# GpSimd's adjacency mask in a graph-attention layer: comparison and product in one operation instead of two

## The chip, the cores and the metric

The kernel runs on all 8 cores of one Trainium2 chip. Each core has its own engines: TensorE (PE, matrix products, with its weight loads shown as PEld), VectorE (DVE), ScalarE (ACT), GpSimd (POOL) and SyncE (SP, which here only issues transfers). The time is the device time of the slowest core in microseconds (us); several runs are made and their median is given.

## The reference

A graph-attention layer over N = 8192 nodes with 256 features, 8 heads of 32 channels, and a dense 8192 x 8192 adjacency matrix of edge weights, most of them zero. Cut to what matters:

```python
h = jnp.maximum(_layernorm(x, axis=-1), 0.0)
hh = (h @ W.T).reshape(n, H, D)
s_src = jnp.einsum('nhd,hd->nh', hh, a_src)
s_dst = jnp.einsum('nhd,hd->nh', hh, a_dst)
attn = s_src[:, None, :] + s_dst[None, :, :]
attn = attn + adj_matrix[:, :, None] * We[:, 0] + be
mask = (adj_matrix > 0)[:, :, None]
attn = jnp.where(mask, attn, -jnp.inf)
attn = jax.nn.leaky_relu(attn, 0.2)
attn = jax.nn.softmax(attn, axis=1)
h_out = jnp.einsum('ijh,jhd->ihd', attn, hh).reshape(n, H * D)
out = x + h_out + h @ Wr.T + br
```

What the change touches is the mask: where an edge weight is not above zero, that pair of nodes must drop out of the softmax.

## The kernel before, in words

Each core owns 1024 output nodes (`OWN`), in two blocks of 512 (`NIB`, `IB`). The kernel has two stretches.

The first stretch runs over all 64 tiles of 128 nodes (`T`). PE projects a tile, ACT copies it out, DVE gathers its logits, and after every 4 tiles (a batch b of `NB` = 16) ACT takes an exponential (`weight(b)`, line 638) and GpSimd multiplies the batch with it (`weigh(b)`, lines 532 and 536). SP stores the weighted batch to `table_dram`. The weighted batch lies in a ring of two, so `weigh(b)` waits for the store of batch b - 2 (`hs_stored`). Just before `weigh(15)` GpSimd makes one reduction across partitions (`spread_ends`, line 541).

The second stretch goes over pairs of source tiles. A pair is a unit u (64 of them over both blocks), two units are a quad q (32 of them, `NQUAD`). For each unit and each of the 8 heads PE makes the scores' rank-27 part in PSUM (line 1192), DVE combines it with a table (`score`, line 980, one instruction of 128 x 1024), ACT takes the exponential in place (line 689), and PE multiplies the weights with the nodes' features (line 1210) and with the sums' columns (line 1213). The units are interleaved by a slot number, 8u + 2m + u mod 2 for head m: unit u starts while the second half of unit u - 1 is under way.

GpSimd makes DVE's tables, one quad at a time, in `tables(q, step)`. It reads the raw adjacency tiles of the quad (`raw`, a ring of two, loaded by SP) and writes `tbl` (a ring of two, with a `down` and an `up` half). `pen`, the mask, has one buffer: it holds 2^100 (`BIG`) where the edge weight is not above zero, and 0 elsewhere. The steps:

- step 0 (line 500): compare `raw` with zero, write 1.0 or 0.0 to `pen`. It waits for the tiles and for the end of the quad before (`tables_ready`).
- step 1 (line 503): multiply `pen` by `BIG`, in place.
- step 2 (line 511): `up` = 5 x `raw`. From q = 2 on it waits until DVE has read the last row of unit 2q - 3 (`e_ready`), which is what frees the buffer in `tbl`.
- step 3 (line 514): `down` = `pen` - `raw`.
- step 4 (line 517): `up` = `up` + `pen`, then `tables_ready` goes up by one. DVE waits for that ahead of the first row of each unit; SP waits for it before it loads the tiles of quad q + 2.

The steps' order on GpSimd is the order of the code. In the first stretch the five steps of quad 0 and two of quad 1 are laid behind chosen batches (`TABLES_AT` = 4, 5, 6, 8, 9, 11, 13): step 0 of quad 1 comes after `weigh(11)`, its step 1 after `weigh(13)`. From the end of the first stretch on the steps of each quad follow each other. After quad 18 GpSimd also does its share of the first block's result (`finish`, lines 562 to 571).

Of the kernel before, what the change touches and what calls it, by code (L numbers as in the profile page):

```python
# [7 lines left out]
ALU = mybir.AluOpType  # L8
# [28 lines left out]
BIG = 2.0 ** 100  # L37
# [51 lines left out]
def gat_layer(nc, x, adj_t, W, We, be, a_src, a_dst, br, W_t, Wr_t, out):  # L89
    ctx = ExitStack()  # L90
    with ctx:
# [3 lines left out]
        def sem(name):  # L95
            return ctx.enter_context(nc.semaphore(name))
# [172 lines left out]
        pen_step = sem("pen_step")  # L269
# [50 lines left out]
        def all_hp_stored(eng):  # L320
            for s in range(HP_RING):
                eng.wait_ge(hp_stored[s], 16 * len(range(s, NB, HP_RING)))
# [153 lines left out]
        def _(gp):  # L476
# [12 lines left out]
            def tables(q, step):  # L489

                pair = raw[:, q % 2].rearrange("p (u t) i -> p u (t i)", u=2)
                pens = pen[:, :, :].rearrange("p (u t) i -> p u (t i)", u=2)
                down, up = tbl[:, q % 2, :, 0, :], tbl[:, q % 2, :, 1, :]
                if step == 0:
                    gp.wait_ge(adj_here[q % 2], 16 * (q // 2 + 1))
                    if q:
                        gp.wait_ge(tables_ready, q)
                    else:
                        gp.wait_ge(rs_stored, 16)
                    gp.tensor_scalar(pens, pair, 0.0, None, ALU.is_le).then_inc(pen_step, 1)  # L500
                elif step == 1:
                    gp.wait_ge(pen_step, 3 * q + 1)
                    gp.tensor_scalar(pens, pens, BIG, 0.0, ALU.mult, ALU.add).then_inc(pen_step, 1)  # L503
                elif step == 2:
                    if q >= 2:
                        gp.wait_ge(e_ready, OP[(2 * q - 3, H - 1)] + 1)
                    elif q == 1:
                        all_hp_stored(gp)
                        gp.wait_ge(weighted, 2 * NB)
                        gp.wait_ge(rest_ready, T)  # L510
                    gp.tensor_scalar(up, pair, 1.0 + KAPPA, 0.0, ALU.mult, ALU.add).then_inc(pen_step, 1)  # L511
                elif step == 3:
                    gp.wait_ge(pen_step, 3 * q + 2)
                    gp.tensor_tensor(down, pens, pair, ALU.subtract)  # L514
                else:
                    gp.wait_ge(pen_step, 3 * q + 3)
                    gp.tensor_tensor(up, up, pens, ALU.add).then_inc(tables_ready, 1)  # L517

            def with_residual(t):
# [29 lines left out]
            for b in range(NB):  # L549
                weigh(b)  # L550
                if b in TABLES_AT:
                    tables(*divmod(TABLES_AT.index(b), 5))
                if b == NB - 2:
                    spread_ends()
# [18 lines left out]
            for q in range(1, NQUAD):  # L573
                for step in range(len(TABLES_AT) - 5 if q == 1 else 0, 5):
                    tables(q, step)
                if q % (UB // 2) == 2 and q > UB // 2:
                    finish(q // (UB // 2) - 1)
# [726 lines left out]
```

## Time and profile before

| what | value |
|---|---|
| median of 3 runs | 849.08 us |
| the runs | 847.7, 849.08, 849.89 us |
| span of the profiled execution, slowest core (core 5) | 846.0 us |
| spans of the 8 cores | 838.7 to 846.0 us |
| PE busy | 791.2 us, 94% |
| DVE busy | 736.3 us, 87% |
| ACT busy | 716.7 us, 85% |
| GpSimd busy | 634.7 us, 75% |

The device time of the profiled execution is not listed beside its span; the span goes from the first to the last instruction of a core, and the runs' median lies 3.1 us above the longest span. The first stretch ends at about 138 us on core 5, and the second fills the rest. A busy share is a mean over both: which engine sets the pace of a stretch is read from that stretch's rows, further down.

### The profile page before, as it was taken

How to read it: one execution, taken by the hardware profiler on the slowest of the kernel's cores; microseconds unless marked ns; L12 is line 12 of the kernel's file. 1: busy time of each engine (PE TensorE's matmuls, PEld its weight loads, DVE VectorE, ACT ScalarE, POOL GpSimd, SP SyncE). 2: the span in 40 equal slices, each digit the busy share in tenths (PEclk: the TensorE clock that was granted, in tenths of full speed). 3: DMA queues.
4: the chain of work that ended last, by engine and by line, in shares of the span. 5: the costliest groups of instructions: out<-in, count | busy, mean ns of one | idle time of the engine just before them, and what ended most of it. 6: DMA issues, size and time to landing. Idle time of an engine off the chain costs nothing.

```text
span 845.9 us, 14328 instructions; the slowest of 8 cores (838.7 to 846.0 us)
## 1 busy us (share of the span) xinstructions
PE 791.2 (94%) x5629; PEld 200.2 (24%) x5633; DVE 736.3 (87%) x954; ACT 716.7 (85%) x866; POOL 634.7 (75%) x224
## 2 busy tenths in 40 slices
PE   5884887999999999999999998999999999999995
PEld 3662663211111111111111111111111111111111
DVE  5787898789999999999999988899999999999982
ACT  3573775689999999999999997899999999999982
POOL 3135683798888888888888888688888888888701
PEclk7997899899999999999999998899999999999998
DMA  6999588322222222222222223222222222222000
GB/s 200 291 213 220 171 211 180 109 77 77 78 77 78 77 78 77 77 78 78 77 77 78 78 78 105 86 78 77 77 78 78 77 77 77 78 79 79 27 1 29
DMA packets 76106, 83.45 MB, mean 99 GB/s; under 512 B 14208, under 2 KB 59264, under 8 KB 76032
## 3 DMA queue, kind: packets, MB, share of 16 engines
q1 hardware_dynamic: 76032, 82.47, 33.6%
q8 instruction: 46, 0.75, 0.4%
q14 instruction: 28, 0.23, 0.1%
HBM read 62.37 MB, written 20.09 MB: 97 GB/s over the span
## 4 chain that ended last, share of the span: by engine, by line
PE 76%; DVE 8%; DMA 7%; issue 3%; POOL 3%; ACT 2%; SPq 1%; DVEq 0%; ACTq 0%; POOLq 0%
PE num L1210 29%; PE den_bank L1213 28%; PE v L1192 18%; DMA ps<-in_x_dram 2%; DMA plain_dram<-tbl 2%; DVE logits L820 2%; DMA raw<-in_adj_dram 1%; DMA table_dram<-stage 1%; DVE ps L980 1%; DVE ps L749 1%; DVE g_log L837 1%; POOL pen L500 1%; DVE q_mid L883 1%; POOL tbl L514 1%; POOL tbl L517 1%
## 5 line engine op out<-in xcount | busy, mean ns | idle before, releaser
L980 DVE SCALAR_TENSOR_TENSOR ps<-v,tbl 128x1024 f32<-128x1024 f32 (+1 forms) x583 | 618.0, 1091 | 64.4 <-POOL tbl L517 28.3
L689 ACT ACTIVATE ps<-ps,shift 128x1024 f32<-128x1024 f32 x512 | 571.8, 1145 | 56.4 <-DVE ps L980 40.6
L1210 PE MATMUL num<-ps,table 128*32 128x512 f32 x2048 | 274.4, 609 | 0.5 <-ACT ps L689 0.3
L1213 PE MATMUL den_bank<-ps,table 128*2 128x512 f32 x2048 | 267.1, 595 | 0.0
L1192 PE MATMUL v<-drow,sel 27*128 27x512 bf16 x1024 | 202.5, 388 | 7.5 <-DVE ps L980 4.5
L500 POOL TENSOR_SCALAR pen<-raw 128x2048 f32<-128x2048 f32 x32 | 171.7, 5365 | 8.1 <-POOL tbl L517 4.5
L1192 PEld LDWEIGHTS v<-drow,sel 27*128 27x128 bf16 x1024 | 48.9, 91 | 442.9 <-DVE ps L980 230.9
L514 POOL TENSOR_TENSOR tbl<-pen,raw 128x2048 f32<-128x2048 f32 x32 | 146.7, 4585 | 2.5
L517 POOL TENSOR_TENSOR tbl<-tbl,pen 128x2048 f32<-128x2048 f32 x32 | 146.6, 4583 | 0.0
L511 POOL TENSOR_SCALAR tbl<-raw 128x2048 f32<-128x2048 f32 x32 | 60.9, 1902 | 72.3 <-DVE ps L980 71.9
L1139 PE MATMUL v<-ps 128*128 128x272 f32 x256 | 77.4, 429 | 19.3 <-ACT ps L624 15.9
L683 ACT ACTIVATE v<-raw 128x512 f32<-128x512 f32 x128 | 70.4, 582 | 4.0 <-DVE ps L980 3.5
L532 POOL TENSOR_TENSOR stage<-tbl,g_all 128x1024 f32<-128x1024 f32 x16 | 30.7, 1920 | 53.5 <-ACT g_all L638 23.7
L503 POOL TENSOR_SCALAR pen<-pen 128x2048 f32<-128x2048 f32 x32 | 60.9, 1902 | 2.7
L1210 PEld LDWEIGHTS num<-ps,table 128*32 128x32 f32 x2048 | 40.8, 108 | 60.1 <-issue 52.9
L1139 PEld LDWEIGHTS v<-ps 128*128 128x128 f32 x256 | 47.8, 207 | 29.0 <-ACT ps L624 18.8
L617 ACT ACTIVATE ps<-ps 128x256 f32<-128x256 f32 x64 | 38.4, 603 | 9.7 <-DVE ps L765 9.7
L820 DVE COPY logits<-tbl 128x16 f32<-128x16 f32 x64 | 31.3, 555 | 14.1 <-ACT tbl L634 11.1
L1213 PEld LDWEIGHTS den_bank<-ps,table 128*2 128x2 f32 x2048 | 27.9, 82 | 60.9 <-issue 60.9
L634 ACT ACTIVATE tbl<-v 128x272 f32<-128x272 f32 x64 | 25.3, 396 | 19.7 <-PE v L1143 9.1
L1110 PE MATMUL num<-eye,ps 128*128 128x128 f32 x128 | 26.3, 290 | 12.8 <-ACT ps L617 8.0
L749 DVE BATCH_NORM_STATS2 ps<-ps 128x6 f32<-128x256 f32 x64 | 23.5, 412 | 8.6 <-DMA ps<-in_x_dram 8.6
(124 smaller groups left out, 207.2 us busy)
## 6 DMA issues: line engine op xcount, KB each, us to landing
raw<-in_adj_dram SPq DMA_DIRECT2D x32, 1024.0 KB, 5.6
table<-table_dram SPq DMA_DIRECT2D x64, 268.0 KB
table_dram<-stage SPq DMA_DIRECT2D x16, 536.0 KB, 5.8
plain_dram<-tbl SPq DMA_DIRECT2D x16, 512.0 KB, 5.9
ps<-in_x_dram SPq DMA_DIRECT2D x3, 2048.0 KB, 21.0
sel<-col_dram SPq DMA_DIRECT2D x128, 6.0 KB
ps<-in_x_dram SPq DMA_DIRECT2D x1, 1024.0 KB, 13.2
resid_dram<-pen SPq DMA_DIRECT2D x1, 1024.0 KB, 13.4
```

The costliest lines, as they stand in the source:

```text
L500: gp.tensor_scalar(pens, pair, 0.0, None, ALU.is_le).then_inc(pen_step, 1)
L503: gp.tensor_scalar(pens, pens, BIG, 0.0, ALU.mult, ALU.add).then_inc(pen_step, 1)
L511: gp.tensor_scalar(up, pair, 1.0 + KAPPA, 0.0, ALU.mult, ALU.add).then_inc(pen_step, 1)
L514: gp.tensor_tensor(down, pens, pair, ALU.subtract)
L517: gp.tensor_tensor(up, up, pens, ALU.add).then_inc(tables_ready, 1)
L683: nc.scalar.activation(V[u % 2][:, j * IB:(j + 1) * IB], raw[:, q % 2, u % 2 * 2 + j, :], ACT.Copy, scale=KAPPA).then_inc(injected, 1)
L689: nc.scalar.activation(two, two, ACT.Exp, bias=shift[:, m:m + 1], scale=scales[m]).then_inc(p_ready, 1)
L980: ins = v.scalar_tensor_tensor(ps[:, u % PS_RING, m, lo:hi, :].rearrange("p t i -> p (t i)"), V[u % 2][:, cols], 0.0, tbl[:, u // 2 % 2, u ...
L1139: ins = mm(projA[t % 2][:, 0:C + 2 * H], hnT[:, t % 4, c, :], wall[:, c, 0:C + 2 * H], start=(c == 0), stop=(c == CK - 1))
L1192: ins = mm(V[u % 2][:, j * IB:(j + 1) * IB], sel[rows, s, m, :], drow[rows, ib, :], start=False, stop=False, skip_group_check=True)
L1210: ins = mm(NUM[part][g * D:(g + 1) * D, :], table[:, s, j, m * D:(m + 1) * D], ps[:, u % PS_RING, m, j, :], start=False, stop=False, skip_ ...
L1213: ins = mm(DEN[g * D:g * D + 2, :], table[:, s, j, C + 3 * g + part:C + 3 * g + part + 2], ps[:, u % PS_RING, m, j, :], start=False, stop= ...
```

## The change

The comparison takes the product with it as its second operator; step 1 becomes empty. Each quad now counts two steps in `pen_step` instead of three, and the two waits on it are renumbered.

```diff
-                    gp.tensor_scalar(pens, pair, 0.0, None, ALU.is_le).then_inc(pen_step, 1)
+                    gp.tensor_scalar(pens, pair, 0.0, BIG, ALU.is_le, ALU.mult).then_inc(pen_step, 1)
                 elif step == 1:
-                    gp.wait_ge(pen_step, 3 * q + 1)
-                    gp.tensor_scalar(pens, pens, BIG, 0.0, ALU.mult, ALU.add).then_inc(pen_step, 1)
+                    pass
                 elif step == 2:
                     if q >= 2:
                         gp.wait_ge(e_ready, OP[(2 * q - 3, H - 1)] + 1)
@@
                     gp.tensor_scalar(up, pair, 1.0 + KAPPA, 0.0, ALU.mult, ALU.add).then_inc(pen_step, 1)
                 elif step == 3:
-                    gp.wait_ge(pen_step, 3 * q + 2)
+                    gp.wait_ge(pen_step, 2 * q + 1)
                     gp.tensor_tensor(down, pens, pair, ALU.subtract)
                 else:
-                    gp.wait_ge(pen_step, 3 * q + 3)
+                    gp.wait_ge(pen_step, 2 * q + 2)
                     gp.tensor_tensor(up, up, pens, ALU.add).then_inc(tables_ready, 1)
```

The instructions of the other engines stand in the same order in both kernels; GpSimd has 252 before and 220 after. In the changed kernel every line behind 503 has a number lower by one.

On GpSimd, in the second stretch, two quads of the kernel before (line 500 is step 0, 503 step 1, 511 step 2, 514 step 3, 517 step 4):

```order
L500 TENSOR_SCALAR pen<-raw 128x2048 [waits tables_ready,adj_here0]
L503 TENSOR_SCALAR pen<-pen 128x2048 [waits pen_step]
L511 TENSOR_SCALAR tbl<-raw 128x2x1024 [waits e_ready]
L514 TENSOR_TENSOR tbl<-pen,raw 128x2x1024 [waits pen_step]
L517 TENSOR_TENSOR tbl<-tbl,pen 128x2x1024 [waits pen_step]
L500 TENSOR_SCALAR pen<-raw 128x2048 [waits tables_ready,adj_here1]
```

The same place in the changed kernel:

```order
L500 TENSOR_SCALAR pen<-raw 128x2048 [waits tables_ready,adj_here0]
L510 TENSOR_SCALAR tbl<-raw 128x2x1024 [waits e_ready]
L513 TENSOR_TENSOR tbl<-pen,raw 128x2x1024 [waits pen_step]
L516 TENSOR_TENSOR tbl<-tbl,pen 128x2x1024 [waits pen_step]
L500 TENSOR_SCALAR pen<-raw 128x2048 [waits tables_ready,adj_here1]
```

One instruction and its wait are gone from between the mask and step 2, which waits for DVE.

On GpSimd, at the end of the first stretch of the kernel before, from the mask of quad 1 to its last step (532 and 536 are `weigh`, here of batches 12 to 15; 541 is the reduction across partitions):

```order
L500 TENSOR_SCALAR pen<-raw 128x2048 [waits tables_ready,adj_here1]
L532 TENSOR_TENSOR stage<-tbl,g_all 128x4x256 [waits hs_stored0,hp_ready,g_ready]
L536 COPY stage<-g_all 128x4x4x2
L532 TENSOR_TENSOR stage<-tbl,g_all 128x4x256 [waits hs_stored1,hp_ready,g_ready]
L536 COPY stage<-g_all 128x4x4x2
L503 TENSOR_SCALAR pen<-pen 128x2048 [waits pen_step]
L532 TENSOR_TENSOR stage<-tbl,g_all 128x4x256 [waits hs_stored0,hp_ready,g_ready]
L536 COPY stage<-g_all 128x4x4x2
L541 ISA
L541 ISA ends_all<-ends 128x32 [waits smax_ready]
L532 ISA
L532 TENSOR_TENSOR stage<-tbl,g_all 128x4x256 [waits hs_stored1,hp_ready,g_ready]
```

The same place in the changed kernel:

```order
L500 TENSOR_SCALAR pen<-raw 128x2048 [waits tables_ready,adj_here1]
L531 TENSOR_TENSOR stage<-tbl,g_all 128x4x256 [waits hs_stored0,hp_ready,g_ready]
L535 COPY stage<-g_all 128x4x4x2
L531 TENSOR_TENSOR stage<-tbl,g_all 128x4x256 [waits hs_stored1,hp_ready,g_ready]
L535 COPY stage<-g_all 128x4x4x2
L531 TENSOR_TENSOR stage<-tbl,g_all 128x4x256 [waits hs_stored0,hp_ready,g_ready]
L535 COPY stage<-g_all 128x4x4x2
L540 ISA
L540 ISA ends_all<-ends 128x32 [waits smax_ready]
L531 ISA
L531 TENSOR_TENSOR stage<-tbl,g_all 128x4x256 [waits hs_stored1,hp_ready,g_ready]
```

The product is gone from between `weigh(13)` and `weigh(14)`; the comparison, with the product in it, stays ahead of `weigh(12)`.

## Rows read from the trace of the kernel before

**Rows 1.** Page, chain of work that ended last, shares by engine.
```profile
PE 76%; DVE 8%; DMA 7%; issue 3%; POOL 3%; ACT 2%; SPq 1%; DVEq 0%; ACTq 0%; POOLq 0%
```

**Rows 2.** Busy time by stretch: PE, PEld, DVE, ACT, POOL (instructions), PE clock, DMA share, GB/s.
```profile
540.00:800.00 260.00, 260.00 (x2000) 44.96 (x1992) 240.16 (x225) 246.42 (x251) 229.02 (x63) 1.00 0.24 77
```

**Rows 3.** GpSimd's timeline, one quad: start us, us, engine, line, op, [idle before].
```profile
549.79 5.36 POOL L500 TENSOR_SCALAR pen<-raw 128x2048 f32<-128x2048 f32 x1 [0.16 <-POOL tbl L517]
555.24 1.90 POOL L503 TENSOR_SCALAR pen<-pen 128x2048 f32<-128x2048 f32 x1
559.37 1.90 POOL L511 TENSOR_SCALAR tbl<-raw 128x2048 f32<-128x2048 f32 x1 [2.23 <-DVE ps L980]
561.35 4.58 POOL L514 TENSOR_TENSOR tbl<-pen,raw 128x2048 f32<-128x2048 f32 x1
565.90 4.57 POOL L517 TENSOR_TENSOR tbl<-tbl,pen 128x2048 f32<-128x2048 f32 x1
570.63 5.36 POOL L500 TENSOR_SCALAR pen<-raw 128x2048 f32<-128x2048 f32 x1 [0.16 <-POOL tbl L517]
...
580.22 1.90 POOL L511 TENSOR_SCALAR tbl<-raw 128x2048 f32<-128x2048 f32 x1 [2.25 <-DVE ps L980]
```

**Rows 4.** DVE's timeline around the same quad, and DVE's waits.
```profile
570.51 19.99 DVE L980 SCALAR_TENSOR_TENSOR ps<-v,tbl 128x1024 f32<-128x1024 f32 x18 [0.86 <-POOL tbl L517]
...
DVE ps L980 <- POOL tbl L517: 31.2, 30, 6.6
```

**Rows 5.** GpSimd by line and form: count, busy us, mean ns, idle before.
```profile
L500 POOL TENSOR_SCALAR pen<-raw 128x2048 f32<-128x2048 f32 x32 | 171.6, 5362 | 5.4 <-POOL tbl L517 4.5 <-DMA raw<-in_adj_dram 1.0
...
L503 POOL TENSOR_SCALAR pen<-pen 128x2048 f32<-128x2048 f32 x32 | 60.8, 1899 | 2.6
L511 POOL TENSOR_SCALAR tbl<-raw 128x2048 f32<-128x2048 f32 x32 | 60.8, 1899 | 74.6 <-DVE ps L980 74.2 <-POOL stage L536 0.3
...
L563 POOL TENSOR_SCALAR inrange<-rsum 128x32 f32<-128x32 f32 x2 | 0.6, 296 | 0.2
```

**Rows 6.** GpSimd's timeline, end of the first stretch.
```profile
119.47 5.36 POOL L500 TENSOR_SCALAR pen<-raw 128x2048 f32<-128x2048 f32 x1
124.80 1.91 POOL L532 TENSOR_TENSOR stage<-tbl,g_all 128x1024 f32<-128x1024 f32 x1
...
128.05 1.91 POOL L532 TENSOR_TENSOR stage<-tbl,g_all 128x1024 f32<-128x1024 f32 x1 [1.18 <-ACT g_all L638]
...
130.20 1.90 POOL L503 TENSOR_SCALAR pen<-pen 128x2048 f32<-128x2048 f32 x1
133.20 1.91 POOL L532 TENSOR_TENSOR stage<-tbl,g_all 128x1024 f32<-128x1024 f32 x1 [1.10 <-DMA table_dram<-stage]
...
141.38 0.45 POOL L541 PARTITION_ALL_REDUCE ends_all<-ends  x1 [6.11 <-issue]
150.27 1.91 POOL L532 TENSOR_TENSOR stage<-tbl,g_all 128x1024 f32<-128x1024 f32 x1 [8.44 <-issue]
...
159.11 4.49 POOL L517 TENSOR_TENSOR tbl<-tbl,pen 128x2048 f32<-128x2048 f32 x1
164.56 5.41 POOL L500 TENSOR_SCALAR pen<-raw 128x2048 f32<-128x2048 f32 x1 [0.97 <-DMA raw<-in_adj_dram]
...
176.33 1.90 POOL L511 TENSOR_SCALAR tbl<-raw 128x2048 f32<-128x2048 f32 x1 [4.38 <-DVE ps L980]
```

**Rows 7.** DVE's and ACT's timelines at the same place.
```profile
137.28 0.16 DVE L937 TENSOR_TENSOR ends<-highest,be_all 128x8 f32<-128x8 f32 x1
...
163.74 3.49 DVE L980 SCALAR_TENSOR_TENSOR ps<-v,tbl 128x1024 f32<-128x1024 f32 x3 [6.60 <-POOL tbl L517]
...
132.40 0.23 ACT L638 ACTIVATE g_all<-g_log 128x32 f32<-128x32 f32 x1
```

**Rows 8.** GpSimd's timeline, earlier: the mask of quad 0.
```profile
81.19 1.90 POOL L503 TENSOR_SCALAR pen<-pen 128x2048 f32<-128x2048 f32 x1
86.72 1.91 POOL L532 TENSOR_TENSOR stage<-tbl,g_all 128x1024 f32<-128x1024 f32 x1 [3.63 <-ACT g_all L638]
```

## The prediction, made before the changed kernel was run

> **What bounds the kernel now.** I read the chain of waits first: PE holds 76% of it and GpSimd 3% [rows 1]. The busy times by stretch say the same of the second stretch: over 260 us of it PE is busy for all 260, at a granted clock of 1.00, which is the 2.4 GHz level, while DVE is busy for 240 and GpSimd for 229 [rows 2]. So PE sets the pace there. GpSimd's timeline gives that pace per quad: line 511 starts at 559.37 and again at 580.22, so a quad lasts 20.85 us [rows 3].
>
> Then I read what ends each wait inside a quad. GpSimd finishes the comparison and the product, stands idle for 2.23 us until DVE frees the table buffer, and only then runs lines 511, 514 and 517 [rows 3]. The way from line 511 to the next comparison is 570.63 - 559.37 = 11.26 us. DVE in turn waits about 0.86 us for line 517 in each quad, 31.2 us over 30 waits, of which 6.6 is a single one [rows 4]. These two waits form a ring (DVE frees, GpSimd fills, DVE goes on), and the mask is not in it: lines 500 and 503 lie in the time ahead of the release. DVE's wait in turn costs PE nothing, by PE's 260 of 260.
>
> At the seam of the two stretches it is otherwise. After weigh(14) GpSimd stands for 6.11 us before the reduction and for 8.44 after it, with nothing in the profile to wait for [rows 6]; then it runs weigh(15) and quad 1's three table steps, and DVE has been idle for 6.60 us when they are done [rows 7]. The reduction's input from DVE was written by 137.44 [rows 7], 3.9 us ahead of its start at 141.38, so it is weigh(14)'s end, and not DVE, from which the reduction is timed. Here GpSimd's own order is the path.
>
> The Trainium skill ("GPSIMD Engine Reference", section on instruction dispatch) says that the first call to a freshly loaded GpSimd routine pays a code load of about 6 us that no instruction shows. By that rule the trace agrees, with its 6.11 us.
>
> **The change part by part.** Removed: 32 products of 1899 ns [rows 5], with the step between starts 559.37 - 2.23 - 555.24 = 1.90 us and 0.09 of handover before it, about 1.98 us each, 63 us of GpSimd's time in all. Of them 29 stand in quads 3 to 31, ahead of an idle time of 2.2 us or more that DVE's release ends; there the idle becomes 2.23 + 1.98 = 4.2 us and nothing starts earlier [rows 3]. Quad 2's product is followed by 4.38 us of idle time with the same releaser [rows 6]. Quad 1's stands ahead of weigh(14), which waited 1.10 us for the store of batch 12; that store doesn't move, so the wait becomes 3.1 us [rows 6]. Quad 0's is followed by 3.63 us of waiting for ACT [rows 8]. So the removal is worth 0 on the path in all 32 places. Nothing new is late next, since the releasers stay as they are. The renumbered waits ask for the mask before line 514 and for step 2 before line 517, as before; SP's loads hang on line 517, which does not move.
>
> Changed: 32 comparisons get a second operator. Call the new duration c; it is 5.36 us with one operator. The trace doesn't show this pair on a large tile, so I bound it. From below: the same shape with two arithmetic operators takes 1.90 us (lines 503 and 511) [rows 5]. From above: a second pass as slow as the comparison, 2 x 5.36 = 10.72 us. In between lies the comparison plus a whole product, 5.36 + 1.90 = 7.26. I take c = 5.36. The reason: lines 503 and 511 do two operators at 1899/2048 = 0.93 ns per element, so two operators as such fit into a pass nearly three times faster than line 500's 2.62 ns; what is slow is the comparison. It is slow on small tiles too only by its length: 296 ns on 32 elements [rows 5] gives (5362 - 296)/2016 = 2.51 ns per element and some 216 ns fixed. A product that fits beside it costs nothing. This is the weakest step, and both ends go into the range.
>
> What c does, by place:
> - Quads 3 to 31: line 500 starts at 549.79 and line 511 at 559.37, so without the product there is room for c = 9.58 - 0.08 = 9.5 us before line 511 is late [rows 3]. Up to there the cost is 0; beyond it GpSimd becomes the pace, with c + 0.08 + 11.26 us per quad.
> - Quad 2: the room is 176.33 - 164.56 = 11.8 us [rows 6]; cost 0.
> - Quad 1: weigh(12) starts at 124.80, the moment the comparison ends, without idle time. Its end lets the store of batch 12 go, and weigh(14) waits for that store [rows 6]. Each us by which c is longer delays weigh(14), the reduction, weigh(15), the tables and DVE, so costs c - 5.36, once.
> - Quad 0: 3.63 us of idle time and the freed 1.98 cover c up to about 10.9 at the first wait that follows [rows 8]; cost 0.
>
> The sum against the profiled execution: 846.0 (span) - 0 (32 products) + 0 (c = 5.36) = 846.0 us. The median of the runs lies 3.1 us above that span, so 849.1 for the median; I say 849.0.
>
> **The rivals.**
> *A, the forecast:* c within about 1 us of 5.36. 849.0 us; its own range 847 to 851.5, which is mostly how runs scatter (847.7 to 849.89).
>
> *B, the product adds to the comparison:* c between 6.4 and 9.5. Only quad 1's place pays: at 7.26 it is +1.9, 851.0 us; at 9.5 it is +4.1, 853.2. For it: GpSimd works per element in program steps, as the 0.93 and 2.62 ns for one shape show. Against it: the 0.93 ns row holds two operators.
>
> *C, slower, GpSimd becomes the pace:* c above 9.5. Its mechanism is that a pair with a comparison goes as two slow passes. At c = 10.72 a quad lasts 10.72 + 0.08 + 11.26 = 22.06 us against 20.85, so +1.21 in some 28 of the 29 quads = +34, and +5.4 at quad 1, minus about 1 us of give between DVE and PE: +38, 887 us. It decides from c = 9.5 on, with some 28 us for each us of c. For it: nothing in the trace shows a comparison followed by anything cheap, and the room is only 4.1 us on 5.36. Against it: the second operator would have to cost over twice a whole product of its own, loads and stores in it.
>
> *D, the pair runs as fast as lines 503 and 511:* c = 1.90, so 3.5 us less per mask. In the quads that only lengthens the idle time before line 511, to about 7.7 us. At quad 1 the store of batch 12 goes earlier, but weigh(14) can't start before ACT's exponential of its batch, at 132.40 + 0.23, and some 0.1 to 0.3 of handover [rows 7], so 133.20 becomes about 132.7: -0.5 us, 848.5. It is within what can't be told from no change. Against it: the comparison alone takes 5.36.
>
> The Trainium skill ("GPSIMD Engine Reference", elementwise cycle accounting) puts a GpSimd loop body of up to two operations at 1.03 cycles per element. By its figures the pair would be an estimated 2048 x 1.03 / 1.2 GHz = 1.76 us and the time D's. Line 503 agrees with that rule, at 1.90 us; line 500, with its 5.36 for one operator, does not, and the measurement decides.
>
> That the change does not take place at all can be left out: the instruction order shows 32 fewer on GpSimd, all else being equal.
>
> **How the numbers follow.** A 0.47, B 0.18, C 0.27, D 0.08. Measurements of this kernel can tell about 0.3%, 2.5 us, from no change. Faster by more than that is in none of the cases; 0.04 stays for what I have overlooked, taken from A and D. Slower by more: all of C (0.27), and of B the part with c above 7.9 (0.09), and 0.01 of A: 0.37. The rest, 0.59, is no change. The range goes from 846.5, the lowest run and D's gain, to 888, to take in C at the bound of c; above it is what a pass slower than any row here would make. Cases on the one side of the forecast hold most of what is left, so the forecast's own range, 847 to 851.5, is the narrower statement.
>
> **What would show it right or wrong.** The duration of line 500 in the trace decides first: 5.36 is A, 7 to 9.5 is B, more is C, 1.9 is D. Right for the removal: the idle time before step 2 (line 510 then) grows from 2.2 to about 4.2 us, the quad stays at 20.85 us and PE busy for all of the stretch; GpSimd's busy time falls by 61 us. With a longer c that idle time shrinks by c - 5.36 from 4.2. Right for the seam: the reduction's start moves by c - 5.36 against the mask's start, with DVE's wait for the tables behind it. The forecast is wrong if PE waits in the second stretch, or if the quad's length changes though line 500 is under 9.5 us, which would mean that step 2's wait is not what sets the ring.

## The result and the profile after

| | before | changed |
|---|---|---|
| median of 20 runs | 848.08 us | 850.7 us |
| ratio, 95% interval | 1 | 1.0027 (1.0016 to 1.0038) |
| line 500, mean | 5.362 us | 7.089 us |
| GpSimd's product, line 503 | 1.899 us x 32 | gone |
| GpSimd busy | 634.7 us | 629.1 us |
| one quad of the second stretch | 20.85 us | 20.84 us |

The changed kernel is slower by 0.27%, some 2.3 us (1.4 to 3.2 by the interval). The forecast was 849.0, no change; the time lies in its range, but small as the rise is, the interval excludes no change. One of the 20 runs (872.04 us), in which the cores of one die showed a lower granted clock, is left out of the ratio, and so are such runs in the ratios further down.

First GpSimd by line and form in the changed kernel, slowest core (count, busy us, mean ns, idle before); it answers to [rows 5]:

```profile
L500 POOL TENSOR_SCALAR pen<-raw 128x2048 f32<-128x2048 f32 x32 | 226.8, 7089 | 8.4 <-POOL tbl L516 4.5 <-DMA raw<-in_adj_dram 3.7
...
L510 POOL TENSOR_SCALAR tbl<-raw 128x2048 f32<-128x2048 f32 x32 | 60.8, 1901 | 79.6 <-DVE ps L979 79.2 <-POOL stage L535 0.3
```

The second operator adds 1.73 us to the comparison. The removed product was 1.90, so the two hardly differ: per quad GpSimd saves 5.36 + 0.09 + 1.90 - 7.09 = 0.26 us. The timeline of one quad and the busy times of the long stretch answer to [rows 3] and [rows 2]:

```profile
575.83 7.08 POOL L500 TENSOR_SCALAR pen<-raw 128x2048 f32<-128x2048 f32 x1 [0.16 <-POOL tbl L516]
585.40 1.90 POOL L510 TENSOR_SCALAR tbl<-raw 128x2048 f32<-128x2048 f32 x1 [2.49 <-DVE ps L979]
...
596.67 7.09 POOL L500 TENSOR_SCALAR pen<-raw 128x2048 f32<-128x2048 f32 x1 [0.16 <-POOL tbl L516]
```

```profile
540.00:800.00 260.00, 260.00 (x2000) 44.99 (x1992) 240.77 (x225) 246.54 (x250) 223.44 (x50) 1.00 0.24 77
```

The idle time before step 2 (line 510 now) is 2.49 us for 2.23; a quad lasts 596.67 - 575.83 = 20.84 us, and PE is busy for all of the stretch at the 2.4 GHz level, as before. Nothing was lost here. So the loss is in the first stretch, and there DVE's timeline shows what the prediction had not looked for. The kernel before, around quad 1's mask (GpSimd runs it from 119.47 to 124.83, [rows 6]):

```profile
119.64 3.50 DVE L837 TENSOR_TENSOR g_log<-logits,be_all 128x32 f32<-128x32 f32 x1
123.18 0.19 DVE L840 TENSOR_TENSOR g_log<-g_log,w_kap 128x32 f32<-128x32 f32 x1
123.29 1.62 DVE L820 COPY logits<-tbl 128x16 f32<-128x16 f32 x4
...
130.34 1.80 DVE L837 TENSOR_TENSOR g_log<-logits,be_all 128x32 f32<-128x32 f32 x1
```

The changed kernel, same place, GpSimd's timeline:

```profile
122.43 7.09 POOL L500 TENSOR_SCALAR pen<-raw 128x2048 f32<-128x2048 f32 x1
```

and DVE's:

```profile
122.48 4.49 DVE L836 TENSOR_TENSOR g_log<-logits,be_all 128x32 f32<-128x32 f32 x1
127.00 0.19 DVE L839 TENSOR_TENSOR g_log<-g_log,w_kap 128x32 f32<-128x32 f32 x1
127.11 2.48 DVE L819 COPY logits<-tbl 128x16 f32<-128x16 f32 x4
129.65 1.91 DVE L836 TENSOR_TENSOR g_log<-logits,be_all 128x32 f32<-128x32 f32 x1
```

The two additions and products of 128 x 32 (836/837 and 839/840) are the same size; one takes 0.19 us, the other 3.50 us before and 4.49 us now. The trace lists no wait ahead of it: the instruction counts as begun and does not get on. The last copy of the group ends at 129.59, when the mask ends at 129.52. A large GpSimd instruction holds up DVE's small instructions, and a longer mask holds them longer.

Quad 0's mask shows what that does to ACT. In the kernel before, the mask and a copy of DVE's beside it, then ACT's next instruction that waits for DVE:

```profile
73.70 5.37 POOL L500 TENSOR_SCALAR pen<-raw 128x2048 f32<-128x2048 f32 x1
74.58 4.51 DVE L820 COPY logits<-tbl 128x16 f32<-128x16 f32 x1 [0.75 <-ACT tbl L634]
83.16 0.60 ACT L617 ACTIVATE ps<-ps 128x256 f32<-128x256 f32 x1 [5.75 <-DVE ps L765]
```

In the changed kernel, behind the mask from 76.59 to 83.69:

```profile
85.76 0.60 ACT L616 ACTIVATE ps<-ps 128x256 f32<-128x256 f32 x1 [6.84 <-DVE ps L764]
```

ACT stands for 5.75 us before and for 6.84 us now, and only behind it comes the exponential of batch 6 that `weigh(6)` waits for.

### The profile page after: what moved, and what is told of

The parts are those of the page before. It is cut to its first block, busy times and chain, and to the rows that moved or that the text cites. A ratio compares the mean times of both kernels' runs of the same rounds, so it can differ in the third digit from the quotient of the medians.

```text
span 851.0 us, 14300 instructions; the slowest of 8 cores (841.9 to 851.0 us)
## 1 busy us (share of the span) xinstructions
PE 790.6 (93%) x5633; PEld 199.8 (23%) x5633; DVE 737.5 (87%) x954; ACT 716.9 (84%) x866; POOL 629.1 (74%) x192
## 4 chain that ended last, share of the span: by engine, by line
PE 78%; DVE 9%; DMA 6%; issue 3%; POOL 2%; ACT 1%; SPq 1%; DVEq 0%; ACTq 0%; POOLq 0%
PE num L1209 29%; PE den_bank L1212 29%; PE v L1191 19%; DMA plain_dram<-tbl 2%; DMA ps<-in_x_dram 2%; DVE logits L819 2%; DVE ps L748 1%; DVE g_log L836 1%; DMA table_dram<-stage 1%; DVE g_log L839 1%; DVE ps L979 1%; DVE q_mid L882 1%; POOL tbl L513 1%; POOL tbl L516 1%; PE v L1138 0%
## 5 line engine op out<-in xcount | busy, mean ns | idle before, releaser
L500 POOL TENSOR_SCALAR pen<-raw 128x2048 f32<-128x2048 f32 x32 | 226.8, 7089 | 8.4 <-POOL tbl L516 4.5
L1109 PE MATMUL num<-eye,ps 128*128 128x128 f32 x128 | 26.6, 292 | 14.1 <-ACT ps L616 7.6
L623 ACT ACTIVATE ps<-num 128x256 f32<-128x256 f32 x64 | 24.5, 384 | 7.4 <-PE num L1109 6.7
```

Source lines behind the costliest of these rows:

```text
L500: gp.tensor_scalar(pens, pair, 0.0, BIG, ALU.is_le, ALU.mult).then_inc(pen_step, 1)
```

## Where the 2.3 us are: time by stage

A start-up that scatters by several us from core to core (the mask of quad 0 begins at 66 to 77 us) hides 2 us in a comparison of spans. I therefore cut each profiled execution at ACT's exponentials (`weight(b)`, line 638 before) and at the end of quad 1's last table step (line 517 before), as a mean over the 8 cores. The start of a batch's exponential comes from ACT's timeline. Quad 0's mask lies between batch 5 and 11, quad 1's behind batch 11. The kernels are those of the experiments below, sorted by what stands in the two places.

```
                              b5 to b11   b11 to b12   b11 to tables   tables to end
before      q0 two   q1 two      45.9         6.2          46.1            681.9
run 1       q0 two   q1 two      45.1         6.3          47.0            681.0
run 3       q0 two   q1 one      45.6         7.2          48.3            681.9
run 4       q0 one   q1 two      47.1         6.3          47.9            681.7
run 2       q0 one   q1 one      47.6         7.2          48.0            681.3
changed     q0 one   q1 one      46.5         7.3          47.3            681.5
run 10      q0 one   q1 one      46.6         7.3          47.3            682.6
run 11      q0 one   q1 one      46.0         7.2          48.2            (work added)
run 12      q0 one   q1 one      47.3         7.2          47.6            (work added)
```

(one: comparison and product in one operation; two: in two.) The last column is the whole second stretch after quad 1's tables: 681.9 before, 681.5 changed. The change costs nothing there. In the first column the six kernels with quad 0's mask in one have a mean of 46.9 (46.0 to 47.6), the three with two 45.6 (45.1 to 45.9): +1.3 us. ACT's waits for DVE's line 765 (the one that ended the 5.75 us above; 764 in the changed kernel) between batches 5 and 11 say the same, again as a mean over the 8 cores: 5.6 to 6.5 us with two, 6.5 to 7.7 with one, in the mean +1.1. In the third column the six with quad 1's mask in one have 47.8, the three with two 47.0: +0.8 us, with a scatter of up to 1.8 between kernels of one kind, so this one is not shown by itself. Over the first and third column together the two kernels with both masks in two have 92.0 and 92.1, the five with both in one 93.8 to 95.6, with a mean of 94.5: +2.4 us, against the 2.3 of the runs.

In the second column the two kinds are cleanly apart, 7.2 to 7.3 against 6.2 to 6.3. That +1.0 us is the difference of the two holds shown above, 4.49 and 3.50 us: on the two cores shown ACT starts the exponential of batch 12 right behind DVE's line 840 (839 now), at 123.40 before and at 127.23 in the changed kernel. What follows scatters because `weigh(14)` waits for two things. On 6 of the 8 cores before and 5 in the changed kernel it waits last for ACT's exponential of batch 14, on the others for the store of batch 12. That exponential starts 15.3 to 15.5 us after batch 11's before, and 16.2 us after it in the changed kernel on 7 of 8 cores. In runs 1 and 4 it was the store on 7 of 8 cores, which lifts their third column.

## The experiments

Every run was measured beside the kernel before, on the same chip, and its ratio is to that. The kernel before had a median of 848.08 us in the result above, 849.66 us beside runs 1 to 4, 850.13 us beside runs 5 to 8 and 849.61 us beside runs 9 to 12. The expectations name times by the first of these; they are best compared by ratio, where the changed kernel stands at 1.0027.

**Runs 1 to 4: which masks cost.** Each takes the changed kernel or the kernel before and sets the form of the masks of quads 0 and 1 apart from the rest. Run 1, from the changed kernel:

```diff
-                    gp.tensor_scalar(pens, pair, 0.0, BIG, ALU.is_le, ALU.mult).then_inc(pen_step, 1)
+                    if q < 2:
+                        gp.tensor_scalar(pens, pair, 0.0, None, ALU.is_le).then_inc(pen_step, 1)
+                    else:
+                        gp.tensor_scalar(pens, pair, 0.0, BIG, ALU.is_le, ALU.mult).then_inc(pen_step, 1)
                 elif step == 1:
-                    pass
+                    if q < 2:
+                        gp.wait_ge(pen_step, before_quad(q) + 1)
+                        gp.tensor_scalar(pens, pens, BIG, 0.0, ALU.mult, ALU.add).then_inc(pen_step, 1)
```

> The changed kernel, with the masks of quads 0 and 1 (the two made in the first stretch) in two operations again; the 30 masks of the second stretch stay in one, 7.09 us each. Theory H: GpSimd's large instruction holds up DVE's small SBUF-to-SBUF instructions until it ends, and DVE is on the path of the first stretch; so the whole cost comes from quads 0 and 1, and this run gives the kernel before, 848.1 us, ratio 1.000. Theory S (the prediction's seam: only quad 1's place pays, through weigh(12) and its store): the same, 848.1. Rival R: the longer mask costs something in each quad of the second stretch: it stays near 850.5, ratio 1.003.

Measured: 851.03 us, ratio 1.0014 (1.0001 to 1.0027).

Run 2 has the condition `q >= 2`.

> The kernel before, with only the masks of quads 0 and 1 made in one operation. H and S: the whole cost is here, 850.7 us, ratio about 1.003. R: 848.2, ratio 1.000. In its trace H expects the time from ACT's exponential of batch 5 to that of batch 6 (quad 0's mask lies between) to be about 1.4 us longer than before as a mean of 8 cores (14.4 before), S expects it unchanged.

Measured: 851.37 us, 1.0022 (1.0010 to 1.0034); batch 5 to 6 on ACT 15.8 us.

Run 3 has `q == 0`.

> The changed kernel with quad 0's mask in two operations, quad 1's in one. H: about half of the cost goes, 849.4 us, and batch 5 to 6 on ACT is back at 14.4 us as a mean of 8 cores while batch 11 to 12 stays about 7.3. S: nothing is won, 850.7.

Measured: 850.19 us, 1.0004 (0.9992 to 1.0017); batch 5 to 6 is 14.1 us, batch 11 to 12 is 7.2.

Run 4 has `q == 1`.

> The changed kernel with quad 1's mask in two operations, quad 0's in one. H: about half of the cost goes, 849.4 us; batch 5 to 6 on ACT stays at 15.8 us, batch 11 to 12 is back at 6.2. S: 1.7 us go and the rest of the difference stays unexplained, 849.0. The two runs on one mask each cannot tell H from S by their times alone; the intervals on ACT do.

Measured: 851.11 us, 1.0016 (1.0001 to 1.0031); batch 5 to 6 is 16.0 us, batch 11 to 12 is 6.3.

By their times the four cannot be told apart: all intervals overlap, and run 1, which should have equalled the kernel before, came out 0.14% over it, which its interval just excludes. That is a miss of the expected time, and I have no cause for it. Run 2, for which the rival R expected 1.000, does speak against R with 1.0010 as the lower end of its interval. By their stages the runs decide more. Batch 5 to 6 on ACT is 14.4 before, 14.4 and 14.1 in runs 1 and 3 (quad 0's mask in two), and 15.8 and 16.0 in runs 2 and 4, against 15.7 in the changed kernel (in one). The 14.4 of the kernel before holds one core whose mask ran 3.7 us ahead of batch 5's exponential; without it the mean is 15.0 (run 11 has such a core too, with 15.0, and 15.7 without). The interval moves with quad 0's mask, which by the prediction (theory S) cost nothing, and so do ACT's waits for DVE given above. The rival of a cost in each quad of the second stretch falls with the table's last column: run 1, with all 30 masks of that stretch in one, has 681.0.

**Runs 5 and 6: the same work in smaller instructions.** If it is the length of the single GpSimd instruction that holds DVE up, four instructions of a quarter help although GpSimd's own time rises. Run 5, from the changed kernel, for q < 2:

```diff
-                    gp.tensor_scalar(pens, pair, 0.0, BIG, ALU.is_le, ALU.mult).then_inc(pen_step, 1)
+                    for n in range(4):
+                        gp.tensor_scalar(pen[:, n, :], raw[:, q % 2, n, :], 0.0, BIG, ALU.is_le, ALU.mult)\
+                          .then_inc(pen_step, 1)
```

> The changed kernel, with the masks of quads 0 and 1 each made as four instructions of 128 x 512 instead of one of 128 x 2048. GpSimd's own time for a mask rises a little (4 x about 1.9 to 2.0 = 7.6 to 7.9 us for 7.09), so weigh(5) and weigh(12) come later by 0.5 to 0.8 us. Theory H (a large GpSimd instruction holds up DVE's small SBUF instructions until it lets go): no DVE instruction of the first stretch that lies beside a mask lasts longer than about 2 us (up to 6.8 in the changed kernel), and ACT's interval from batch 5 to 6 shrinks from 15.8 by 1 us or more. Theory Q (it is only GpSimd's queue: weigh(5) and weigh(12) come later, and everything waits for them): DVE's long instructions stay or the interval grows by 0.5 to 0.8 us, time 851 to 852.

Measured: 848.99 us, 0.9983 (0.9963 to 1.0002). No DVE instruction beside these masks lasts over 0.72 us, where one of 6.80 lay beside the mask of the changed kernel on core 2. Batch 5 to 6 fell from 15.7 to 9.3 us, far more than the 1 us asked for. GpSimd's timeline and, behind it, DVE's beside the four pieces:

```profile
75.55 7.98 POOL L508 TENSOR_SCALAR pen<-raw 128x512 f32<-128x512 f32 x4
```

```profile
76.07 0.17 DVE L830 COPY logits<-tbl 128x16 f32<-128x16 f32 x1 [3.27 <-ACT tbl L644]
76.15 0.35 DVE L773 RECIPROCAL ps<-ps 128x32 f32<-128x32 f32 x1
76.53 0.19 DVE L775 SCALAR_TENSOR_TENSOR ps<-ps 128x32 f32<-128x32 f32 x1
77.67 0.53 DVE L830 COPY logits<-tbl 128x16 f32<-128x16 f32 x1 [0.95 <-ACT tbl L644]
```

In the changed kernel DVE's instructions beside a mask in one piece (76.59 to 83.69), the last of them already beside `weigh(5)`, which follows at 83.77, read:

```profile
76.59 7.10 POOL L500 TENSOR_SCALAR pen<-raw 128x2048 f32<-128x2048 f32 x1
```

```profile
76.64 4.51 DVE L839 TENSOR_TENSOR g_log<-g_log,w_kap 128x32 f32<-128x32 f32 x1
81.06 2.65 DVE L819 COPY logits<-tbl 128x16 f32<-128x16 f32 x1
81.14 2.58 DVE L762 RECIPROCAL ps<-ps 128x32 f32<-128x32 f32 x1
83.78 1.95 DVE L764 SCALAR_TENSOR_TENSOR ps<-ps 128x32 f32<-128x32 f32 x1
```

DVE is through with its copy, reciprocal and two-input instruction before the mask is done, instead of after it. The reciprocal's 2.58 us for 0.35 are no hold of its own: it ends with the copy ahead of it (83.71 and 83.72), and in run 7, where no copy is held ahead of it, it takes 0.34 us inside the same mask. GpSimd's mask itself became longer (7.98 for 7.10), which the rival theory Q, GpSimd's queue alone, would have charged.

The gain does not last. Batch 5 to 11 is 43.9 us for 46.5 in the changed kernel, and batch 11 to the tables 49.3 for 47.3, so that 0.8 us of the 6.4 are left at the end of quad 1's tables. In between ACT now waits 3.2 us (mean of 8 cores) for `weigh`, which it did not in the changed kernel: GpSimd's queue is next in line, as Q has it. The runs' ratios put the gain over the changed kernel at 0.44%, 3.7 us; the stages of this one execution do not show where the rest came from.

Run 6 puts all of quad 0's table steps into quarters as well:

```diff
+                    if q == 0:
+                        for n in range(4):
+                            gp.tensor_tensor(quarter_of(down, n), pen[:, n, :], raw[:, q % 2, n, :], ALU.subtract)
+                    else:
                         gp.tensor_tensor(down, pens, pair, ALU.subtract)
...
```

> As the run before, and all of quad 0's table steps in four pieces too (lines 511, 514, 517 of the first stretch: 1.9, 4.6 and 4.6 us as one piece). H: DVE's instructions of 4.66 us beside lines 514 and 517 shrink to 1.3 us or less, and the first stretch gets shorter by 2 us or more: 846 to 849 us. Q: nothing gained, 0.5 to 1 us lost.

Measured: 848.25 us, 0.9975 (0.9956 to 0.9994). DVE's longest instruction beside quad 0's other steps fell from 4.7 to 2.0 us, where 1.3 was expected. Batch 5 to 11 takes 39.0 us, for 46.5 in the changed kernel and 45.9 before. It is the only version whose interval lies wholly below the kernel before. Of the 7.5 us won up to batch 11 some 3.5 are given back by the tables of quad 1 (b11 to tables is 50.8 for 47.3), since GpSimd's own serial work, with the two gaps around the reduction, is next in line there: `weigh(11)` starts 2.9 us after its exponential, for 0.3 in the changed kernel.

**Run 7: another kind of DVE instruction.** GpSimd's work stays; the gathering copy becomes a maximum over one element, which gives the same values:

```diff
-                kept = v.tensor_copy(logits[:, :, t, :],
-                                     hp[:, t % (HP_RING * BT), C:].rearrange("p (m h) -> p m h", m=2))
+                kept = v.tensor_reduce(logits[:, :, t, :],
+                                       hp[:, t % (HP_RING * BT), C:].rearrange("p (m h x) -> p m h x", m=2, x=1),
+                                       AX.X, ALU.max)
```

> The changed kernel with DVE's 64 gathering copies of 128 x 16 (line 820 before) made as a maximum over one element, which yields the same numbers by another instruction of DVE. GpSimd's work is untouched. H, if what is held up is a matter of the DVE instruction's kind (the small copies and two-input ones were held, the two reductions beside them never were): no copy lasts over 0.3 us, and the time falls by 1 to 3 us to 848 to 850. Q: DVE's kind of instruction does not matter, 850.7.

Measured: 849.01 us, 0.9983 (0.9966 to 1.0000). Batch 5 to 6 takes 11.0 us, batch 5 to 11 40.4, and batch 11 to the tables 50.7, together 2.7 less than in the changed kernel. None of the 64 gathers lasts over 0.17 us on any core. GpSimd's mask, and DVE's timeline beside it:

```profile
75.59 7.10 POOL L500 TENSOR_SCALAR pen<-raw 128x2048 f32<-128x2048 f32 x1
```

```profile
77.33 0.17 DVE L819 TENSOR_REDUCE logits<-tbl 128x16 f32<-128x16 f32 x1 [1.70 <-ACT tbl L633]
77.42 0.34 DVE L762 RECIPROCAL ps<-ps 128x32 f32<-128x32 f32 x1
77.79 2.35 DVE L764 SCALAR_TENSOR_TENSOR ps<-ps 128x32 f32<-128x32 f32 x1
81.09 0.17 DVE L819 TENSOR_REDUCE logits<-tbl 128x16 f32<-128x16 f32 x1 [0.95 <-ACT tbl L633]
82.14 0.17 DVE L819 TENSOR_REDUCE logits<-tbl 128x16 f32<-128x16 f32 x1 [0.88 <-ACT tbl L633]
```

All three gathers lie inside the mask, and take 0.17 us each; the two-input instruction between them is still held, for 2.35 us. The GpSimd instruction is the same, so it is the kind of the DVE instruction that decides whether it is held. For two-input instructions the moment counts as well: on all 8 cores they get through 4.5 to 4.6 us after the start of a mask of 7.09 us, the one above at 80.14, and those of 128 x 32 that start later in it take 0.19 us.

The Trainium skill ("SBUF — State Buffer", section on who interferes with whom) states that DVE's copies in a two-port mode, and its instructions with two SBUF inputs, share an exclusive port pair with GpSimd, and that a reduction on trn2 never contends. By that rule the trace agrees on the copies, the two-input instructions and the reductions. It also says that the one who issued first holds the pair for its whole instruction. The copies of 16 columns that start inside a mask in one piece bear that out, as they end when the mask ends. Two-input instructions do not: they got through once inside the mask, some 4.55 us after its start of 7.09 in the changed kernel and 3.7 of 5.36 before, and the measurement decides.

**Run 8: runs 6 and 7 together.**

> The last two together, as a try at a version faster than both kernels. H: 845 to 848. Q: 851 to 852.

Measured: 850.17 us, 0.9993 (0.9970 to 1.0017): a miss. Batch 5 to 11 takes 38.1 us, hardly less than in run 6, and what follows until quad 1's tables takes 52.9; `weigh(11)` now starts 4.5 us after its exponential. Once the holds are short, shortening them again buys nothing, as GpSimd's serial part ends the stretch. Of the two, run 6 has the lower ratio, though their intervals overlap.

**Run 9: a larger dose in the first stretch.** The masks of quads 0 and 1 made twice over:

```diff
                     gp.tensor_scalar(pens, pair, 0.0, BIG, ALU.is_le, ALU.mult).then_inc(pen_step, 1)
+                    if q < 2:
+                        gp.wait_ge(pen_step, before_quad(q) + 1)
+                        gp.tensor_scalar(pens, pair, 0.0, BIG, ALU.is_le, ALU.mult).then_inc(pen_step, 1)
```

> The changed kernel, with the masks of quads 0 and 1 made twice over (7.09 + 0.08 + 7.09 us each); all else the same. A larger dose of what the change adds. Theory H (both places pay, since DVE is held up in both): about +7.2 us less some give in each place, together +9 to +14, 858 to 863 us. Theory S (the prediction's: only quad 1's place pays, one for one): +7.2, 856 (quad 0's second pass lies over its 5.5 us of cover by 3.4 us, so up to 859). Rival R (cost in the second stretch): unchanged, 850.7. In the trace H expects ACT's interval from batch 5 to 6 to grow from 15.8 by about 7 us, S by at most 3.4.

Measured: 863.46 us, 1.0165 (1.0121 to 1.0210). By ratio it is 1.4%, some 11.7 us, above the changed kernel, for 2 x 7.17 us of GpSimd work added; H had +9 to +14, S about +5 to +8, and the interval, some 4 us to either side, just reaches S. Batch 5 to 11 takes 50.8 us (+4.3), batch 11 to the tables 55.0 (+7.7), tables to end 682.0. So both places pay, 12.0 us together, and R falls. Between H and S this run does not decide. S allowed quad 0's place up to 3.4 us at this dose. Batch 5 to 6, where H expected +7 and S at most +3.4, is 16.0 us, +0.3: a miss for H. Quad 0's share came one and two batches later (ACT now waits for `weigh`'s copy, line 544 in this kernel, as its waits show). Quad 1's is GpSimd's own order: `weigh(12)` starts 7.2 us later after batch 11's exponential than in the changed kernel.

```profile
ACT tbl L642 <- POOL stage L544: 6.5, 2, 3.9
```

So at this dose ACT also waits for GpSimd's queue, and not for DVE's hold alone.

**Runs 10 and 11: how much room the second stretch has.** One more pass over the mask in quads 2 to 31, of 1.90 us (times 1.0 plus 0.0) in run 10, and of 7.09 (the mask again) in run 11.

> The changed kernel, with one more pass over the mask (times 1.0, plus 0.0; 1.90 us) in quads 2 to 31, so that mask work lasts 7.09 + 0.08 + 1.90 = 9.07 us there. The prediction's reading of the ring (room for 9.5 us before line 511 is late) expects a quad still at 20.85 us, the idle time before step 2 down to about 0.5 us, and the time of the changed kernel, 850.7. A rival reading, by which GpSimd's longer work costs time in the second stretch in any case, expects up to 30 x 1.98 = 59 us more.

Measured: 852.02 us, 1.0033 (1.0011 to 1.0056). GpSimd's timeline:

```profile
639.14 7.08 POOL L506 TENSOR_SCALAR pen<-raw 128x2048 f32<-128x2048 f32 x1 [0.16 <-POOL tbl L524]
646.31 1.90 POOL L510 TENSOR_SCALAR pen<-pen 128x2048 f32<-128x2048 f32 x1
648.70 1.90 POOL L518 TENSOR_SCALAR tbl<-raw 128x2048 f32<-128x2048 f32 x1 [0.50 <-DVE ps L987]
...
659.98 7.08 POOL L506 TENSOR_SCALAR pen<-raw 128x2048 f32<-128x2048 f32 x1 [0.16 <-POOL tbl L524]
```

The idle time is 0.50 us, a quad 20.84 us: 59 us of GpSimd work were added for at most about 1 us of time (ratio 1.0033 for 1.0027, within the interval; tables to end 682.6 for 681.5).

> The changed kernel, with the mask made twice over in quads 2 to 31: 7.09 + 0.08 + 7.09 = 14.26 us, beyond the room of 9.5. The ring reading expects GpSimd to set the pace at 14.26 + 0.08 + 11.26 = 25.6 us per quad for 20.85, no idle time before step 2, and about 28 to 29 x 4.75 = 133 to 138 us more: 984 to 989 us. If the time rises by far less, the ring has give that the reading missed.

Measured, as the median of two runs: 991.56 us, 1.1676 (1.1626 to 1.1726), by ratio some 140 us above the changed kernel for 133 to 138 expected, with an interval of some 4 us to either side. From quad 1's tables to the end it takes 819.7 us for 681.5, 138.2 more. DVE's waits:

```profile
DVE ps L987 <- POOL tbl L524: 117.7, 30, 6.5
```

Busy time by stretch:

```profile
540.00:800.00 260.00, 234.26 (x1637) 39.05 (x1635) 199.51 (x187) 200.88 (x205) 255.50 (x56) 0.90 0.22 67
```

GpSimd is now busy for 255.50 of 260 us, DVE waits 117.7 us for it where it was 31.2 [rows 4], and PE's granted clock over the stretch is 0.90, between its two levels, now that PE stands idle for a while in each quad. What that fall costs is contained in these times and is not separated.

**Run 12: what GpSimd charges for an operator.** Twelve more instructions over 128 x 2048 at the end of the program, each as

```diff
+            gp.wait_ge(pen_step, 2 * NQUAD + 1)
+            gp.tensor_scalar(into, tile, 0.0, BIG, ALU.is_le, ALU.mult).then_inc(pen_step, 1)
```

> The changed kernel, with twelve more GpSimd instructions at the end, each over 128 x 2048 of float32 with other operators; only their durations are read. Known: compare alone 5.36, compare and multiply 7.09, multiply and add 1.90 us. Theory 1 (a comparison costs by itself, a further operator adds 1.73 us to it, arithmetic pairs are free): multiply alone, and every arithmetic pair, 1.90; multiply then compare about 7.1; compare then add 7.1. Theory 2 (multiply and add is the one fast form, everything else goes a general way in which the first operator costs about 5.36 and the second 1.73): multiply alone 5.36, multiply and multiply, add and multiply, maximum and minimum all 7.1.

GpSimd's timeline of them. The lines are: 579 compare; 581 compare, multiply; 583 compare, add; 585 multiply; 587 multiply, multiply; 589 multiply, add; 591 multiply, subtract; 593 add, multiply; 595 maximum; 597 multiply, maximum; 599 multiply, compare; 601 maximum, minimum.

```profile
802.59 5.36 POOL L579 TENSOR_SCALAR pen<-raw 128x2048 f32<-128x2048 f32 x1
808.04 7.09 POOL L581 TENSOR_SCALAR pen<-raw 128x2048 f32<-128x2048 f32 x1
815.21 7.10 POOL L583 TENSOR_SCALAR pen<-raw 128x2048 f32<-128x2048 f32 x1
822.39 5.38 POOL L585 TENSOR_SCALAR pen<-raw 128x2048 f32<-128x2048 f32 x1
827.85 1.90 POOL L587 TENSOR_SCALAR pen<-raw 128x2048 f32<-128x2048 f32 x1
829.83 1.90 POOL L589 TENSOR_SCALAR pen<-raw 128x2048 f32<-128x2048 f32 x1
831.81 7.10 POOL L591 TENSOR_SCALAR pen<-raw 128x2048 f32<-128x2048 f32 x1
839.00 1.90 POOL L593 TENSOR_SCALAR pen<-raw 128x2048 f32<-128x2048 f32 x1
840.97 5.69 POOL L595 TENSOR_SCALAR pen<-raw 128x2048 f32<-128x2048 f32 x1
846.75 7.09 POOL L597 TENSOR_SCALAR pen<-raw 128x2048 f32<-128x2048 f32 x1
853.92 7.09 POOL L599 TENSOR_SCALAR pen<-raw 128x2048 f32<-128x2048 f32 x1
861.09 7.09 POOL L601 TENSOR_SCALAR pen<-raw 128x2048 f32<-128x2048 f32 x1
```

The one run of this kernel took 880.73 us, with the added work in it. Both theories miss a part. A multiply alone takes 5.38, like a comparison, so it is not the comparison that is slow (theory 1 falls). But three of the pairs are fast and not one: multiply and multiply, multiply and add, add and multiply; a subtract in second place already costs 7.10. All else tried takes 5.4 to 5.7 with one operator and 7.09 to 7.10 with two. The lone multiply is 2.8 times as long as a multiply with an idle "plus 0.0".

## Why the prediction was right or wrong, point by point

- *The forecast, no change:* wrong. The time rose by 0.27% and the interval excludes no change. Two steps failed: the value of c, and the cost of nothing at quad 0's mask.
- *The value of c, 5.36 us:* wrong, it is 7.09. The bounds held it (1.90 to 10.72) and it fell into case B, which had 0.18. The step that failed is the inference from lines 503 and 511 that a second operator fits into a pass and that "what is slow is the comparison". Run 12 shows both rows to be of a fast form to which the comparison does not belong; within the slow form the second operator has its price, 1.73 us. The nearest row for c was 5.36 + 1.90 = 7.26, comparison plus a whole pass, which the prediction named and did not take.
- *Quad 0's mask costs nothing:* wrong, it costs about 1.3 us. The 3.63 us of idle time behind it [rows 8] were counted as cover. They ended with ACT, but ACT was itself waiting for DVE (5.75 us before, 6.84 now), and DVE was held up by the very mask. Runs 5 and 7, which change only how long or whether DVE is held, take 6.4 and 4.8 us out of batch 5 to 6. An idle time is cover only if what ends it does not depend on the work that is to be hidden.
- *Quad 1's mask costs c - 5.36, once:* the place was right, the mechanism in part. By c = 7.09 it would be 1.73 us. Against batch 11's exponential the reduction starts 1.6 us later in the mean of the 8 cores (25.9 for 24.3 us), and the tables end 1.3 us later, but over all kernels the stages show 0.8 with a scatter larger than that. The path that was taken from [rows 6], from `weigh(12)` through its store to `weigh(14)`, holds on 2 of 8 cores before and 3 now. On the others `weigh(14)` waits last for ACT's exponential, which is later because DVE was held up by the mask. The product that held DVE up once more at 130.20 [rows 6] is gone, which gives some back: batch 13 to 14 takes 4.4 us in the mean for 4.8.
- *The 32 removed products are worth nothing:* right for the second stretch, where 681.9 and 681.5 us stand from the tables of quad 1 to the end. In the first stretch it was not looked at that the product holds DVE up as well: the addition of 1.80 us at 130.34 lies beside the one at 130.20 [rows 6], and without it takes 0.19 (at 134.98 in the changed kernel).
- *Room for c up to 9.5 us in quads 3 to 31, and c + 11.34 us per quad beyond:* right, shown from both sides by run 10 (9.07 us of mask, a quad of 20.84 us) and run 11 (14.26 us, 138.2 us more behind the tables for 133 to 138).
- *Rivals C and D:* neither took place. Their common point, that only the duration of line 500 decides, left out the other engine.
- *The seam:* the prediction read the reduction as timed from weigh(14)'s end. The gaps around the reduction stand in the changed kernel too, 7.62 and 8.19 us for 6.11 and 8.44 before [rows 6]. Over both kernels and runs 1 to 10 the reduction starts 8.5 to 9.1 us after `weigh(14)` starts, in the mean of each kernel's 8 cores, while its distance from DVE's last input goes from 4.3 to 7.8, which fits the reading:

```profile
146.53 0.45 POOL L540 PARTITION_ALL_REDUCE ends_all<-ends  x1 [7.62 <-issue]
155.17 1.91 POOL L531 TENSOR_TENSOR stage<-tbl,g_all 128x1024 f32<-128x1024 f32 x1 [8.19 <-issue]
```

- *Case B's sum:* for c = 7.09 its own rule gives +1.7 us; measured +2.3 (1.4 to 3.2 by the interval). That it is near is luck in part: it puts nothing at quad 0, where some 1.3 us arose, and more at quad 1 than the 0.8 that the stages show.

## What to carry to other kernels

Before you call an engine's idle time cover, follow its releaser one step further back, and look whether the engine behind it was slowed by the work that you move. Read the durations of the small instructions of the other engine beside a large GpSimd instruction: a DVE copy of 16 columns that takes 4.5 us in one place and 0.17 us in another is held, and no wait of DVE's shows it. Here cutting the large instruction into quarters, or taking another kind of DVE instruction, brought the ratio from 1.0027 to 0.9983, while merging two operators into one cost time. Then look what is next in line: of the 6.4 us that the quarters took out between two batches, 0.8 were left at the end of the stretch.

## What was new about the hardware

- GpSimd's instruction with a tensor and two scalar operators over 128 x 2048 float32 took 1.90 us for the three pairs of multiply and add that were run (add with add was not); 5.36 to 5.69 us with one operator (comparison, multiply, maximum), and 7.09 to 7.10 us with two of which one is another.
- A GpSimd mask of 7.09 us held DVE's two-input instructions of 32 columns until some 4.55 us after its start, and one of 5.36 us until 3.7 us; those that came later in it took 0.19 us. It held DVE's copies of 16 columns to its end, up to 6.80 us. Reductions beside it took their usual 0.17 us, and a reciprocal with no copy ahead of it 0.34 us. DVE's instructions of the second stretch, with one input in PSUM, did not change (1222 ns mean over 128 x 1024 in both kernels).
- Four GpSimd instructions of 128 x 512 cost 7.98 us for the 7.10 of one of 128 x 2048, and yet the stretch became shorter by 6.4 us between two batches, and by 2.7 up to batch 11.
